# Earlier subtractions, other PSUM banks for the last unit, and an end taken tile by tile in a two-layer graph kernel

### What is the reference?

```python
# x: (2048, 256), adj: (2048, 2048); Wq, Wk, Wv: (256, 2048), Wout: (2048, 256)
q = (x @ Wq).reshape(h, n, d)
k = (x @ Wk).reshape(h, n, d)
v = (x @ Wv).reshape(h, n, d)
a = jnp.einsum('hnd,hmd->hnm', q, k) * scale
a = a + spatial_encoding + edge_encoding          # both are adj here
mask = spatial_encoding == 0.0
a = jnp.where(mask, -1000000.0, a)
a = jax.nn.softmax(a, axis=-1)
a = jnp.where(mask, 0.0, a)
out = jnp.einsum('hnm,hmd->hnd', a, v)
out = out.transpose(1, 0, 2).reshape(n, h * d)
x = _layernorm(x + out @ Wout)
```

### What was edited?

Each pair's subtraction and exponential are issued a step earlier, the last unit's two pairs further for all but its first. The maximum is spread at the end of a unit's first step instead of in its second. The last unit's products go to the banks of `score` and `extra` instead of `acc`, and its last pair is multiplied tile by tile. The statistics of the first 8 row tiles move to steps ahead of the last score; ScalarE normalises the first 14 tiles, with factors from GpSimd (the first 12 tiles) or VectorE; the last 4 tiles are summed, divided and measured one at a time. The diff without declarations and stores:

```diff
-    TAIL = C
+    LAST = PAIRS - C
+    def subtract_at(p):
+        if p == LAST:
+            return PAIRS
+        return p + BEHIND - 2 if p > LAST - 3 else p + BEHIND - 1
...
+        def output(u, t):
+            if u < UNITS - 1:
+                return acc[:, t, :]
+            return score[:, t, :] if t < RC else extra[t - RC][:]
...
-        EARLY, LATE = list(range((NB - 1) * TPB)), list(range((NB - 1) * TPB, NT))
+        PARTS = [list(range(2 * TPB)), list(range(2 * TPB, 3 * TPB)), list(range(3 * TPB, NT - 2)), list(range(NT - 2, NT))]
...
+            def scale(part):
+                cols = slice(PARTS[part][0], PARTS[part][-1] + 1)
+                pool.wait_ge(var_done, part + 1)
+                pool.wait_ge(w_lo_pool, lows)
+                pool.wait_ge(capped_done, QUADS * (UNITS - 1 + part))
+                nc.gpsimd.tensor_tensor(rstd[:, 2, cols], rstd[:, 0, cols], neg_half[:, cols], ALU.pow).then_inc(std_done, 1)
+                pool.wait_ge(std_done, part + 1)
+                nc.gpsimd.tensor_tensor(rstd[:, 3, cols], rstd[:, 1, cols], rstd[:, 2, cols], ALU.mult).then_inc(scaled, 1)
+                pool.wait_ge(scaled, part + 1)
...
+                if step == PAIRS - 2:
+                    scale(0)
+                if step == STEPS - 3:
+                    scale(1)
...
+            def product(p, c, rc, t):
+                rows, o = slice(t * P, (t + 1) * P), output(p // C, t)
+                first, end = c == 0 and rc == 0, c == C - 1 and rc == RC - 1
+                v_hi, v_lo = vp_hi[:, c * RC + rc, :], vp_lo[:, c * RC + rc, :]
+                nc.tensor.matmul(o[:, 0:VW], pt_hi[p % 2][:, rc, rows], v_hi, start=first, stop=False)
+                nc.tensor.matmul(o[:, 0:D], pt_hi[p % 2][:, rc, rows], v_lo, start=False, stop=False)
+                return nc.tensor.matmul(o[:, 0:VW], pt_lo[p % 2][:, rc, rows], v_hi, start=False, stop=end)
             def attend(p):
                 u, c = divmod(p, C)
                 pe.wait_ge(pt_split, p + 1)
                 pe.wait_ge(x_free, at["vp", u // NB, c] + 1)
-                if c == 0 and u > 0:
+                if c == 0 and 0 < u < UNITS - 1:
                     pe.wait_ge(acc_free, u)
-                for rc in range(RC):
-                    first, end = c == 0 and rc == 0, c == C - 1 and rc == RC - 1
-                    v_hi, v_lo = vp_hi[:, c * RC + rc, :], vp_lo[:, c * RC + rc, :]
+                if p == LAST:
+                    pe.wait_ge(biased, PAIRS)
+                    pe.wait_ge(x_free, len(at))
+                if p < PAIRS - 1:
+                    for rc in range(RC):
+                        for t in range(TPB):
+                            last = product(p, c, rc, t)
+                    last.then_inc(attended, 1)
+                else:
                     for t in range(TPB):
-                        rows = slice(t * P, (t + 1) * P)
-                        nc.tensor.matmul(acc[:, t, 0:VW], pt_hi[p % 2][:, rc, rows], v_hi, start=first, stop=False)
-                        nc.tensor.matmul(acc[:, t, 0:D], pt_hi[p % 2][:, rc, rows], v_lo, start=False, stop=False)
-                        last = nc.tensor.matmul(acc[:, t, 0:VW], pt_lo[p % 2][:, rc, rows], v_hi, start=False, stop=end)
-                last.then_inc(attended, 1)
+                        for rc in range(RC):
+                            last = product(p, c, rc, t)
+                        last.then_inc(tile_done, 1)
...
+            def normalize(tiles, part):
+                act.wait_ge(scaled, part + 1)
+                for t in tiles:
+                    nc.scalar.activation(y[:, t, :], y[:, t, :], ACT.Identity, bias=rstd[:, 3, t:t + 1], scale=rstd[:, 2, t:t + 1]).then_inc(normed, 1)
...
-                    exponentials(step - BEHIND)
                     attention_hi(step - BEHIND)
+                for p in (step - BEHIND + 1, step - BEHIND + 2):
+                    if 0 <= p < PAIRS and subtract_at(p) == step:
+                        exponentials(p)
...
+                if step in (PAIRS - 1, PAIRS):
+                    i = (step - PAIRS + 1) * TPB
+                    normalize(PARTS[0][i:i + TPB], 0)
+            nc.scalar.activation(junk[:], ref_mask[:], ACT.Sqrt, scale=-1.0)
+            normalize(PARTS[1], 1)
+            standard(2)
+            normalize(PARTS[2], 2)
+            standard(3)
...
+            def tile_sum(t):
+                n = (NB - 1) * TPB + t
+                cols = slice(n, n + 1)
+                dve.wait_ge(tile_done, t + 1)
+                dve.wait_ge(den_step, 3 * UNITS - 2 + 2 * t)
+                nc.vector.tensor_tensor(den[:, cols], output(UNITS - 1, t)[:, D:D + 1], masked_sum[:, cols], ALU.add).then_inc(den_step, 1)
+                dve.wait_ge(den_step, 3 * UNITS - 1 + 2 * t)
+                nc.vector.reciprocal(rden[:, cols], den[:, cols]).then_inc(den_step, 1)
+            def tile_output(t):
+                n = (NB - 1) * TPB + t
+                dve.wait_ge(den_step, 3 * UNITS + 2 * t)
+                dve.wait_ge(acc_free, UNITS - 1 + t)
+                nc.vector.scalar_tensor_tensor(out=y[:, n, :], in0=output(UNITS - 1, t)[:, 0:D], scalar=rden[:, n:n + 1],
+                                               in1=y[:, n, :], op0=ALU.mult, op1=ALU.add).then_inc(acc_free, 1)
+            def tile_stats(t):
+                dve.wait_ge(acc_free, UNITS + t)
+                row_stats([(NB - 1) * TPB + t])
...
-                if 0 <= step - BEHIND < PAIRS - TAIL:
-                    subtract_max(step - BEHIND)
+                for p in (step - BEHIND + 1, step - BEHIND + 2):
+                    if 0 <= p < PAIRS and p != LAST and subtract_at(p) == step:
+                        subtract_max(p)
                 if j == 0 and 0 < u <= UNITS:
                     block_max(u - 1)
-                if step >= PAIRS and j == 0 and u == UNITS:
+                if step == PAIRS:
                     gather_quads(u - 1)
+                    attention_lo(step - BEHIND)
                     combine_quads(u - 1)
                     copy_quads(u - 1)
-                if step >= PAIRS and j == 1 and u == UNITS:
                     spread_max(u - 1)
-                if PAIRS - TAIL <= step - BEHIND + 1 < PAIRS:
-                    subtract_max(step - BEHIND + 1)
-                if j == LAG - C and u >= 2:
+                    subtract_max(LAST)
+                if j == LAG - C and 2 <= u < UNITS:
                     take_output(u - 2)
                 early = extras(step)[:1] if step < LAG else []
...
-                    if j == 1 and u > 0:
-                        spread_max(u - 1)
...
-                if 0 <= step - BEHIND < PAIRS:
+                if 0 <= step - BEHIND < PAIRS and step != PAIRS:
                     attention_lo(step - BEHIND)
...
                 if step < PAIRS and j == 0 and u > 0:
                     copy_quads(u - 1)
+                    spread_max(u - 1)
+                if j == LAG - C and u == UNITS:
+                    take_output(u - 2)
...
-                k = step - PAIRS
-                if 0 <= k < 4:
-                    row_stats(EARLY[2 * k:2 * k + 2])
-                if k in (4, 5):
-                    row_stats(EARLY[2 * k:2 * k + 2])
-                if k == 6:
-                    row_moments(EARLY)
-            normalize(EARLY, 1)
-            take_output(UNITS - 1)
-            dve.wait_ge(acc_free, UNITS)
-            row_stats(LATE)
-            row_moments(LATE)
-            normalize(LATE, 2)
+                if step == PAIRS - C - 2:
+                    dve.wait_ge(acc_free, UNITS - 3)
+                    row_stats(PARTS[0][:TPB])
+                if step == PAIRS - 4:
+                    dve.wait_ge(acc_free, UNITS - 2)
+                    row_stats(PARTS[0][TPB:])
+                if step == PAIRS - 3:
+                    row_moments(0)
+                if step in (STEPS - 7, STEPS - 6):
+                    i = (step - STEPS + 7) * 2
+                    dve.wait_ge(acc_free, UNITS - 1)
+                    row_stats(PARTS[1][i:i + 2])
+                if step == STEPS - 5:
+                    row_moments(1)
+            tile_sum(0)
+            tile_output(0)
+            tile_sum(1)
+            tile_stats(0)
+            tile_output(1)
+            tile_sum(2)
+            tile_stats(1)
+            tile_output(2)
+            row_moments(2)
+            tile_sum(3)
+            tile_stats(2)
+            tile_output(3)
+            row_scales(2)
+            cols = slice(PARTS[2][0], PARTS[2][-1] + 1)
+            nc.vector.scalar_tensor_tensor(out=rstd[:, 3, cols].rearrange("p (t o) -> p t o", o=1), in0=mv[:, cols, 0:1], scalar=-1.0,
+                                           in1=rstd[:, 2, cols].rearrange("p (t o) -> p t o", o=1), op0=ALU.mult, op1=ALU.mult).then_inc(scaled, 1)
+            tile_stats(3)
+            row_moments(3)
+            row_scales(3)
+            for t in PARTS[3]:
```

(60 more changed lines are left out.)

### Where does the old version spend its time?

How to read it: one execution, slowest core, us unless ns; L and a number is a source line. 1 busy time by engine, 2 the same in 40 slices (tenths; PEclk the granted TensorE clock), 3 DMA queues, 4 the chain that set the end, 5 groups by cost and what they waited for, 6 DMA issues and landing times.

```text
span 2180.7 us, 37756 instructions
## 1 busy us (share of the span) xinstructions
PE 2105.7 (97%) x14616; PEld 1952.7 (90%) x14616; DVE 1919.8 (88%) x2586; ACT 1009.8 (46%) x1413; POOL 701.2 (32%) x653
## 2 busy tenths in 40 slices
PE   7999969999999999999999999999999999999996
PEld 6999957888999999999999999999999999999986
DVE  6999958899989888898889888988898889888888
ACT  4788842333443444444444444444444443444334
POOL 0344447667321342124212422143213321332100
PEclk8999989999999999999999999999999999999998
DMA  3544246444423332233333332333223323332221
GB/s 106 197 149 149 94 156 213 158 146 147 139 92 102 106 122 93 97 103 125 97 97 102 118 105 96 101 118 110 94 97 115 115 95 99 107 114 89 87 68 39
DMA packets 90370, 248.55 MB, mean 114 GB/s; under 512 B 10208, under 2 KB 34400, under 8 KB 88032
## 3 DMA queue, kind: packets, MB, share of 16 engines
q1 hardware_dynamic: 67456, 176.45, 24.6%
q0 software_dynamic: 20288, 68.17, 9.6%
q10 hardware_dynamic: 2464, 1.71, 0.3%
HBM read 208.54 MB, written 37.75 MB: 113 GB/s over the span
## 4 chain that ended last, share of the span: by engine, by line
PE 76%; DVE 5%; issue 2%; ACT 0%; POOL 0%; DVEq 0%; ACTq 0%
PE l_acc L979 11%; PE l_acc L981 10%; PE l_acc L980 10%; PE l_score L919 10%; PE l_score L920 10%; PE l_score L921 10%; PE l_extra L919 5%; PE l_extra L921 5%; PE l_extra L920 5%; DVE l_pt_lo L1095 1%; DVE l_ring L1235 1%; DVE l_run L1185 1%; DVE l_ring L1172 0%; DVE xt L1235 0%; DVE x L1261 0%
## 5 line engine op out<-in xcount | busy, mean ns | idle before, releaser
L979 PE MATMUL l_acc<-l_vp_hi,l_pt_hi 128*128 128x258 f32 x2048 | 585.0, 286 | 15.8 <-DVE x L1261 9.9
L981 PE MATMUL l_acc<-l_vp_hi,l_pt_lo 128*128 128x258 f32 x2048 | 580.8, 284 | 0.0
L980 PE MATMUL l_acc<-l_vp_lo,l_pt_hi 128*128 128x256 f32 x2048 | 577.8, 282 | 0.0
L848 POOL TENSOR_TENSOR l_w_lo<-w_raw,l_w_hi 128x512 fp32r<-128x512 f32 x182 | 292.0, 1604 | 811.1 <-ACT l_w_hi L1011 809.7
L1031 ACT ACTIVATE l_ring<-l_ring 128x1024 f32<-128x1024 f32 x164 | 174.0, 1061 | 540.5 <-DVE l_ring L1235 540.4
L919 PE MATMUL l_score<-l_qt_hi,l_kt_hi 128*128 128x512 f32 x1024 | 407.8, 398 | 6.2 <-DVE l_ring L1172 4.2
L979 PEld LDWEIGHTS l_acc<-l_vp_hi,l_pt_hi 128*128 128x128 f32 x2048 | 389.8, 190 | 21.9 <-issue 10.9
L921 PE MATMUL l_score<-l_qt_hi,l_kt_lo 128*128 128x512 f32 x1024 | 404.8, 395 | 0.0
L920 PE MATMUL l_score<-l_qt_lo,l_kt_hi 128*128 128x512 f32 x1024 | 404.6, 395 | 0.0
L980 PEld LDWEIGHTS l_acc<-l_vp_lo,l_pt_hi 128*128 128x128 f32 x2048 | 391.6, 191 | 3.3
L981 PEld LDWEIGHTS l_acc<-l_vp_hi,l_pt_lo 128*128 128x128 f32 x2048 | 390.0, 190 | 0.0
(11 more groups left out here) (186 smaller groups left out, 4221.9 us busy)
## 6 DMA issues: line engine op xcount, KB each, us to landing
l_bias_t<-bias_scratch SPq DMA_DIRECT2D x224, 512.0 KB, 3.2
l_adj_n<-in_adj_dram SPq DMA_DIRECT2D x8, 2048.0 KB, 8.2
at_scratch<-l_raw SPq DMA_DIRECT2D x64, 256.0 KB, 2.2
l_bias_t<-at_scratch SPq DMA_DIRECT2D x32, 512.0 KB, 4.0
bias_scratch<-l_bias_t POOLq DMA_DIRECT2D x32, 512.0 KB, 3.8
w_raw<-in_L_gnn_Wv_dram POOLq DMA_DIRECT2D x64, 256.0 KB, 3.3
w_raw<-in_L_gnn_Wq_dram POOLq DMA_DIRECT2D x62, 256.0 KB, 3.3
w_raw<-in_L_gnn_Wk_dram POOLq DMA_DIRECT2D x56, 256.0 KB, 3.3
```

The costliest lines, as they stand in the source:

```text
L848: nc.gpsimd.tensor_tensor(lo, w_raw_tile(w), hi.bitcast(f32), ALU.subtract).then_inc(w_lo_pool, 1)
L979: nc.tensor.matmul(acc[:, t, 0:VW], pt_hi[p % 2][:, rc, rows], v_hi, start=first, stop=False)
L980: nc.tensor.matmul(acc[:, t, 0:D], pt_hi[p % 2][:, rc, rows], v_lo, start=False, stop=False)
L981: last = nc.tensor.matmul(acc[:, t, 0:VW], pt_lo[p % 2][:, rc, rows], v_hi, start=False, stop=end)
```

### How fast was the old version?

| what | value |
|---|---|
| time, median of 3 (lowest to highest) | 2181.95 us (2179.71 to 2181.97) |
| time of the profiled execution | 2182.47 us |
| its span | 2180.7 us |
| TensorE (PE) busy | 2105.7 us, 97% |
| VectorE (DVE) busy | 1919.8 us, 88% |
| ScalarE (ACT) busy | 1009.8 us, 46% |
| GpSimd (POOL) busy | 701.2 us, 32% |
| one vector subtraction of 128x1024, L1235 and L1095 | 1344 and 1343 ns |
| one exponential and one copy of 128x1024 on ScalarE, L1031 and L1037 | 1061 and 1051 ns |

### What was predicted before the run?

TensorE was taken to bound layer 1, so gains came only from the last 57 us: about 4 us in the drain and 2.5 in the tail, together 6.5, making 2181.95 into 2175.5 us, range 2171.5 to 2179.5.

### Faster or slower?

The edit hardly moved the run time (+0.46%).

The changed kernel took 2191.19 us (median of 6 runs, 2188.17 to 2193.68), the kernel before 2181.58 us in the same session (median of 6). The ratio is 1.0046, with a 95% interval of 1.0036 to 1.0057: 0.46% slower. The profiled executions took 2193.68 and 2182.47 us, so their spans lie 11.2 us apart where the medians lie 9.6.

What follows compares the result with a forecast made beforehand.

Steps and rivals of the forecast that it cites:

- a subtraction made a pair earlier can win nothing there; VectorE keeps the same work: Inside layer 1, where TensorE bounds the kernel: no gain from the earlier subtraction, with VectorE's work unchanged.
- the sum: Forecast gain, taken only from the last 57 us: about 4 us plus about 2.5 us, together 6.5 us.
- TensorE busy for 100 of 100 us: Profile window inside layer 1, at granted clock 1.00, taken to show that TensorE bounds the kernel there.
- VectorE's average of 88%: VectorE busy for 88.27 of 100 us in the same window inside layer 1.
- The range's slow side: Upper end of the predicted range, 2179.5 us; ending slower by over 0.2% got a chance of 0.04.
- The strongest way to end slower: Fuller vector steps and ScalarE's normalisations make TensorE wait and drop its clock, costing more than 11 us: 2187 us.
- the drain: Matmuls after the last score: removing the accumulator's wait and moving the last subtractions earlier gains about 4 us.
- the tail: From the accumulator's end to the end, 10.3 us: tile-by-tile vector work under the last products saves about 2.5 us.
- The last unit's second pair: In the drain: its start moves from about 2150 to about 2145, with 1 us lost later.
- where I had 1: Late in the drain: 1 us of the gain is lost to the displaced output of unit 30.
- The one gap of about 5 us: In the drain: four ScalarE normalisations, about 0.4 us each, ahead of pair 247's copy leave this gap.
- the 10.3 us: Length the prediction gave the tail, from the accumulator's end to the end, 6.2 of them vector work.

### Why was the prediction wrong?

The main cause first. The kernel became 0.46% slower (2191.19 us against 2181.58) because moving the subtraction and the exponential a pair ahead made ScalarE copy the weights about 1 us earlier in a step. With that, GpSimd's subtraction of the weights' remainder started just ahead of VectorE's large subtractions, and these then took up to 2.32 us instead of 1.22. The whole loss lies in the loop over the 256 pairs of a block of queries and a chunk of keys, from the first bias addition to the last: 1822.5 us, before 1805.1. With GpSimd's subtraction cut to 8 of 256 columns, the loop took 1795.6 us in the changed kernel and 1795.0 us in the kernel before.

**The step that failed: in the loop, where TensorE bounds the kernel, "a subtraction made a pair earlier can win nothing there; VectorE keeps the same work".** The first half held: the earlier subtraction won nothing. The second half was taken to mean that nothing could be lost either, and the sum had no term for the loop. It lost 17.4 us; with the old order put back for all but the last 20 pairs and the new end kept, the loop took 1807.2 us, and the kernel 2178.04 us. VectorE kept the same instructions in the loop, but for a few early statistics, and not the same durations. In the page before, a mean of 1343 ns stood for the remainder `pt_lo` beside 1220 ns for the bias addition of the same size, which reads PSUM: the waiting for GpSimd was already in the kernel, about 0.12 us an instruction, and I read it as the instruction's cost. With GpSimd's subtraction cut short, the mean of `pt_lo` was 1219 ns. What the change moved was when GpSimd starts.

**TensorE busy for 100 of 100 us did not make the loop safe.** That window lies inside a head, a stretch of 32 pairs in four units of 8. At the start of each head VectorE has no idle time for several steps, because projections, the output weights and a unit's output fall together. In the fourth head VectorE needed 23.7 us instead of 21.3 for the same instructions up to its first unit's output, and TensorE waited 0.96 us for it. The third to seventh heads went from 226.9 to about 228.3 us, and over the whole run TensorE waited 12 times instead of 4 for a unit's output. VectorE's average of 88% said nothing of these steps.

**The range's slow side named the wrong place.** The strongest way to end slower was put into the drain (fuller vector steps, ScalarE's normalisations, a lower clock), at 2187 us. The end gained. The loss was 17.4 us in the loop, less 4.2 us won at the end and 2 us by an earlier start of the loop (316.7 us instead of 318.7), together the 11.2 us between the spans of the two profiled executions.

**The end: mechanism right, the drain mis-sized.** I had forecast 4 us from the drain (the matmuls after the last score) and 2.5 us from the tail (what follows the last matmul). From the last bias addition to the last matmul's start the trace has 46.5 us before (2123.84 to 2170.34) and 45.15 us after (2139.21 to 2184.36): 1.35 us. The last unit's second pair was to start 5 us sooner and started 2.1 us sooner; of that 0.7 us were lost later, where I had 1. The one gap of about 5 us that I expected, ahead of pair 247, the last one before the last unit, came as said:

```profile
2154.76 0.58 PE L1006 MATMUL l_acc<-l_vp_hi,l_pt_hi 128*128 128x258 f32 x1 [4.87 <-DVE l_pt_lo L1155]
...
2184.36 0.28 PE L1008 MATMUL l_extra<-l_vp_hi,l_pt_lo 128*128 128x258 f32 x1
```

The first line is pair 247's first matmul, the second the last matmul of all. After the gap the granted clock was 0.50 from 2154 to 2160 us, the 1.2 GHz level, and the pair's 24 matmuls kept TensorE busy for 5.24 us, where a pair takes about 2.9 us at the full clock. My sum had no term for these 2.4 us. They make up most of the 2.9 us by which the second pair came late. Nor did the change remove such pairs: before, the two at 2138.62 and 2145.49 took 4.2 us each from their first matmul's start to their last's, instead of 2.8. The tail behind the last matmul went from 10.1 us (2170.62 to 2180.7) to 7.3 us (2184.64 to 2191.9), 2.8 us gained against 2.5 forecast; the 10.3 us that I had counted from the accumulator's end were counted from the last matmul's start. So the end as a whole gave 4.2 us where I had 6.5, and with the old order in the loop the kernel took 0.9986 of the time before.

**Shown, and not shown.** Shown: that the loss comes with the earlier subtraction and what was moved with it (put back, 15.3 of 17.4 us are gone), that ScalarE's order carries most of it (with the exponential ahead of the copy again and VectorE in the changed order, 12.5 of 17.4 us came back and the kernel took 2181.25 us), and that without the long GpSimd instruction the two loops differ by 0.6 us, in one run each. Open: how the 9.0 us of the first two heads divide among single instructions. In the first head, where GpSimd also adds the mask to the bias, VectorE's stretched instructions lost 5.3 us more than before and the head 4.7. In the second they lost only 0.7 us more and the head 4.3, and 2.0 us of that stayed with the old order put back. With the narrowed GpSimd instruction the two heads together take 448.9 us, and 449.5 us in the kernel before with the same edit. Open too: why the loop started 2 us earlier.

### What carries over to other kernels?

When a change moves an instruction on one engine, follow what it releases on the others: here ScalarE's copy came 1 us earlier and sent GpSimd into VectorE's way. Compare the mean duration of a vector instruction with that of the same shape which reads PSUM; a mean of 1343 ns beside 1220 ns is waiting that the busy time hides, and it can grow without any instruction being added. Whether it costs anything depends on where it falls. Judge a bound where the work is densest (here the first four steps of each head), not from a window in the middle.

### What did the runs show of the hardware that I had not expected?

- A VectorE instruction with both inputs in SBUF that starts behind a GpSimd subtraction takes longer by nearly what GpSimd still has to run: 2.32 us instead of 1.22 with GpSimd 0.08 us ahead, 2.02 with it 0.35 us ahead. It goes the other way too: a GpSimd subtraction that started 0.74 us into a `pt_lo` took 1.62 us, and one that started ahead of its `pt_lo` took 1.28 us.
- Of 264 VectorE instructions with an input in PSUM that started while GpSimd's subtraction ran (both kernels, second head on), none took more than 0.01 us longer.
- The same stretches cost time in one place and none in another. With GpSimd's instruction narrowed, the loop of the kernel before took 1795.0 us instead of 1805.1. All of that was won in the first head (222.6 us instead of 234.8); the third to seventh took 226.9 us with it and without. That is more than the change could win at the end. It was not tested whether the first head gained by the meetings alone or also because GpSimd itself had less to do there.
- After 4.87 us without a matmul TensorE ran its next pair at a granted clock of 0.50.
